# Attention block: probabilities transposed by VectorE squares and block transfers, weights reloaded by head

### Which function is being tuned?

```python
y = (x - mean) / jnp.sqrt(var + EPS)
y = y * gn_weight[None, :, None, None] + gn_bias[None, :, None, None]
y = y.reshape(b, c, s).transpose(0, 2, 1)            # s = 1024, c = 512
q, k, v = jnp.split(y @ qkv_w.T + qkv_b, 3, axis=-1) # 4 heads of 128
attn = jax.nn.softmax(jnp.einsum('bhqd,bhkd->bhqk', q, k) * scale, axis=-1)
o = jnp.einsum('bhqk,bhkd->bhqd', attn, v)
return x + (o.transpose(0, 2, 1, 3).reshape(b, s, c) @ out_w.T + out_b)
```

### What was edited?

The 32 TensorE transposes of a unit are gone. VectorE transposes each scaled tile in squares of 32x32 into a new buffer `blocks`; 16 transfers of 128 KB on SyncE's queue then put the squares in place in `turned` (SBUF to SBUF, runs of 512 bytes). ScalarE copies the high part to `turned_hi`, 2 of the 8 key chunks at a time, and GpSimd subtracts in place to leave the low part in `turned`. There is one `blocks` and one `turned`, and the 16 transfers of a unit are issued when the unit before has been attended in full. GpSimd scales all four tiles. Scores are made one unit further ahead than before. The buffers take the place of the weights: the split weights of q, k, v are stored once to DRAM, and 1.5 MB are loaded back for each head, into two slots. The output of a unit stands in another column order, which the copies of `o` undo.

```diff
-        w_hi = sb("w_hi", [P, HEADS, 3, CC, D], F32R)
-        w_lo = sb("w_lo", [P, HEADS, 3, CC, D], F32R)
+        w_now = sb("w_now", [P, 2, 2, PIECE], F32R)
...
+        blocks = sb("blocks", [P, KEYS, GROUPS, P])
+        turned = sb("turned", [P, KEYS, HALF], F32R)
+        turned_hi = sb("turned_hi", [P, KEYS, HALF], F32R)
...
+            # SyncE
+            def move_blocks(n):
+                for a in range(GROUPS):
+                    for g in range(GROUPS):
+                        sp.dma_start(
+                            turned[g * SQ:(g + 1) * SQ, :, a * P:(a + 1) * P].bitcast(F32),
+                            blocks[a * SQ:(a + 1) * SQ, :, g, :],
+                        ).then_inc(turned_landed[n % 2], DMA_DONE)
...
+                    if n < UNITS or not last:
+                        sp.wait_ge(blocks_ready, TILES * UNITS * b + TILES * (n + 1))
+                        sp.sem_inc(sp_turn, 1)
+                        sp.wait_ge(attend_done, PAIRS * (UNITS * b + n))
+                        move_blocks(n)
...
+            # GpSimd
+            def low_part(unit, i):
+                pool.wait_ge(hi_ready, PAIRS * unit + i + 1)
+                pair = slice(2 * i, 2 * i + 2)
+                pool.tensor_tensor(turned[:, pair, :], turned[:, pair, :].bitcast(F32),
+                                   turned_hi[:, pair, :].bitcast(F32), ALU.subtract).then_inc(lo_ready, 1)
...
+                    if scored:
+                        scale(ahead, 0)
+                        scale(ahead, 1)
+                    if attends:
+                        low_part(here, 0)
+                    if scored:
+                        scale(ahead, 2)
+                        scale(ahead, 3)
+                    if attends:
+                        low_part(here, 1)
...
+                    if attends:
+                        low_part(here, 2)
+                        low_part(here, 3)
...
+            # ScalarE
+            def high_part(b, n, i):
+                act.wait_ge(turned_landed[n % 2], landed_by(b, n))
+                pair = slice(2 * i, 2 * i + 2)
+                act.activation(turned_hi[:, pair, :], turned[:, pair, :].bitcast(F32), ACT.Copy).then_inc(hi_ready, 1)
...
+                    if attends:
+                        high_part(b, s, 0)
+                    if scored:
+                        exponential(ahead, 2)
+                        exponential(ahead, 3)
+                    if attends:
+                        high_part(b, s, 1)
...
+            # VectorE
+            def turn(unit, t):
+                dve.wait_ge(probs_ready, TILES * unit + t + 1)
+                dve.transpose(
+                    blocks[:, :, :, t * SQ:(t + 1) * SQ].rearrange("p k g j -> p (k g) j"),
+                    probs[:, t, :].rearrange("p (b j) -> p b j", j=SQ),
+                ).then_inc(blocks_ready, 1)
...
+            # TensorE, for s in 1..8
+                    results = list(segment(s, last))
+                    attend_pairs(s - 1, 2)
+                    while results and results[0][0] == "tv":
+                        fill(results.pop(0))
+                    if s < UNITS - 1 or not last:
+                        scores(UNITS * b + s + 1, 2)
+                        scores(UNITS * b + s + 1, 3)
+                    for result in results:
+                        fill(result)
+                    if s < UNITS:
+                        attend_pairs(s, 0)
+                        if s < UNITS - 2 or not last:
+                            begin_scores(s + 2)
```

More of the change, by code:

```diff
@@ L42 @@
 RING = 3
-HI_SLOTS = 4
 BN = 6
+PASSES = 3
+PIECE = 3 * CC * D
+QUERY = CC * D
+SCALE = float(D) ** -0.5
+DMA_DONE = 16
+LANDED = DMA_DONE * GROUPS * GROUPS
 GAMMA, BETA, QKV_B, OUT_B = 0, CC, 2 * CC, 2 * CC + 3 * HEADS
 VECTORS = OUT_B + CC
[L51 to L64, removed]
@@ L102, in results @@
[L102 to L128, removed]
@@ L129, with segment @@
[L129 to L140, removed]
+NEXT = HEADS
+FIRST_RESULTS = [("mean", 0, 0), ("variance", 0, 0), ("k", 0, 0), ("k", 0, 1), ("q", 0, 0),
+                 ("vt", 0, 0), ("vt", 0, 1), ("q", 0, 1), ("tv", 0, 0), ("tv", 0, 1)]
+def segment(s, last):
+    h = s // 2
+    if last and s >= 6:
+        return {6: [("tv", 3, 0), ("tv", 3, 1)], 7: [("project", 0, m) for m in range(CC)],
+                8: [("project", 1, m) for m in range(CC)]}[s]
+    keys = [("k", h + 1, 0), ("k", h + 1, 1), ("q", h + 1, 0)]
+    turned = [("tv", h, 0), ("tv", h, 1)]
+    if s == 0:
+        return keys
+    if s == 8:
+        return turned + [("project", 1, m) for m in range(CC)]
+    if s % 2 == 0:
+        return turned + ([("variance", 0, 0)] if s == 4 and not last else []) + keys
+    mean = [("mean", 0, 0)] if s == 3 and not last else []
+    queries = [("vt", h + 1, 0), ("vt", h + 1, 1), ("q", h + 1, 1)]
+    return mean + queries + ([("project", 0, m) for m in range(CC)] if s == 7 else [])
@@ new lines, in in_order, with two_parts, __init__, count @@
+def in_order(last):
+    return [r for s in range(9) for r in segment(s, last)]
+def two_parts(result):
+    return result[0] in ("q", "k", "tv")
+START_N = len(FIRST_RESULTS)
+START_HI = sum(map(two_parts, FIRST_RESULTS))
+BATCH_N = len(in_order(False))
+BATCH_HI = sum(map(two_parts, in_order(False)))
+assert BATCH_N % RING == 0
+class Place:
+    def __init__(self, results, n_before, hi_before):
+        self.results, self.n_before, self.hi_before = results, n_before, hi_before
+    def count(self, result):
+        return self.n_before + self.results.index(result) + 1
+    def bank(self, result):
+        return (self.count_here(result) - 1) % RING
+    def count_here(self, result):
+        first = 0 if self.results is FIRST_RESULTS else START_N
+        return first + self.results.index(result) + 1
+    def hi_count(self, result):
+        return self.hi_before + sum(map(two_parts, self.results[:self.results.index(result) + 1]))
@@ L141, in attention_program, with batch_place @@
+FIRST = Place(FIRST_RESULTS, 0, 0)
+def batch_place(b, last):
+    return Place(in_order(last), START_N + BATCH_N * b, START_HI + BATCH_HI * b)
+def attention_program(nc, x, w_qkv, w_out, vectors, w_split, out):
     ctx = ExitStack()
@@ L298, in batch @@
             def batch(b, last):
+                place = batch_place(b, last)
+                load_weights(2, START_N + BATCH_N * b)
                 if not last:
@@ L302, in batch @@
                     for c in range(CC):
-                        sp.dma_start(x_in[:, c, :], x[b + 1, c * P:(c + 1) * P, :]).then_inc(x_loaded[c], 16)
-                for half in range(2):
-                    for m in range(CC):
[L307 to L315, removed]
+                        sp.dma_start(x_in[:, c, :], x[b + 1, c * P:(c + 1) * P, :]).then_inc(x_loaded[c], DMA_DONE)
@@ new lines, in batch @@
+                for n in range(1, UNITS + 1):
+                    if n == UNITS:
+                        for m in range(CC):
+                            store(m, 0)
+                    if n < UNITS or not last:
[3 more added lines that the diff above has]
+                        move_blocks(n)
+                    if n == UNITS:
+                        for m in range(CC):
+                            load_rows(m, 0)
+                    if n == 2:
+                        load_weights(3, place.count(("q", 1, 1)))
+                    if n in (4, 6) and not last:
+                        load_weights(n // 2 + 2, place.count(("q", n // 2, 1)))
@@ L317, in _ @@
+                for m in range(CC):
+                    store(m, 1)
+                if not last:
+                    for m in range(CC):
+                        load_rows(m, 1)
             with sp.Fori(0, BATCHES - 1) as b:
@@ new lines, in high, with exponential @@
+            def high(place, result):
+                act.wait_ge(ring_ready, place.count(result))
+                if result[0] == "tv":
+                    act.activation(pair_of(result)[0], psum_of(place, result), ACT.Copy).then_inc(ring_hi, 1)
+                else:
+                    act.activation(pair_of(result)[0], psum_of(place, result), ACT.Identity,
+                                   bias=bias(result)).then_inc(ring_hi, 1)
+            def exponential(unit, t, transposed=True):
+                if transposed:
+                    act.wait_ge(blocks_ready, TILES * (unit - 1) + t + 1)
+                act.wait_ge(max_ready, TILES * unit + t + 1)
+                act.activation(probs[:, t, :], scores_of(t), ACT.Exp, bias=neg_max[:, t:t + 1],
+                               accum_out=row_sum[:, t:t + 1]).then_inc(exp_ready, 1)
@@ L444, in _ @@
             weights(1)
-            y_parts(0)
+            for c in range(CC):
+                y_part(0, c)
             for i in range(2, HEADS + 1):
@@ new lines, in _ @@
+            high(FIRST, ("q", 0, 1))
+            exponential(1, 0)
+            exponential(1, 1)
+            high(FIRST, ("tv", 0, 0))
```

(243 more changed lines are left out.)

604 lines of the change are left out of this document (200 added, 404 removed).

### What does the profiler show before the change?

How to read it: one execution, slowest core, us unless ns; L and a number is a source line. 1 busy time by engine, 2 the same in 40 slices (tenths; PEclk the granted TensorE clock), 3 DMA queues, 4 the chain that set the end, 5 groups by cost and what they waited for, 6 DMA issues and landing times.

```text
span 3354.3 us, 50290 instructions
## 1 busy us (share of the span) xinstructions
PE 3319.7 (99%) x16960; PEld 2780.8 (83%) x16960; DVE 2155.5 (64%) x3285; ACT 1553.8 (46%) x2574; POOL 535.5 (16%) x490
## 2 busy tenths in 40 slices
PE   7999999999999999999999999999999999999999
PEld 6888888888888888888888888888888888888887
DVE  6666657666566665666656666666665657656665
ACT  4544535445444444444444444444544445445443
POOL 3111201112111121111112111120111211112111
PEclk9999999999999999999999999999999999999999
DMA  3011020100101001020010200102001020010101
GB/s 113 1 42 36 4 74 1 54 24 10 67 1 69 9 18 59 1 77 1 26 52 1 77 1 26 52 1 77 1 26 52 1 77 1 26 52 1 51 1 38
DMA packets 47280, 109.04 MB, mean 33 GB/s; under 512 B 5344, under 2 KB 5344, under 8 KB 46816
## 3 DMA queue, kind: packets, MB, share of 16 engines
q1 hardware_dynamic: 46800, 104.88, 8.9%
q10 hardware_dynamic: 144, 0.01, 0.0%
HBM read 71.32 MB, written 33.55 MB: 31 GB/s over the span
## 4 chain that ended last, share of the span: by engine, by line
PE 97%; issue 2%; DVE 1%; POOL 1%; ACT 0%; DMA 0%; DVEq 0%; POOLq 0%; ACTq 0%
PE bank L676 41%; PE attended L676 21%; PE ring L676 19%; PE ring L817 10%; PE ring L836 3%; PE bank L698 1%; PE ring L698 1%; DVE rows L604 0%; DVE vt L593 0%; POOL x_in L350 0%; POOL wo_lo L366 0%; DVE bn L503 0%; DMA vec<-vectors_dram 0%; POOL w_lo L366 0%; PE bank L703 0%
## 5 line engine op out<-in xcount | busy, mean ns | idle before, releaser
L589 DVE TENSOR_TENSOR turned_lo<-ring,turned_hi 128x512 fp32r<-128x512 f32 x1024 | 676.1, 687 | 402.5 <-ACT turned_hi L424 335.8
L424 ACT ACTIVATE turned_hi<-ring 128x512 fp32r<-128x512 f32 x1024 | 595.0, 600 | 635.2 <-PE ring L836 372.4
L357 POOL TENSOR_SCALAR probs<-probs,row_scale 128x1024 f32<-128x1024 f32 x384 | 433.6, 1129 | 2573.6 <-DVE row_scale L546 2573.5
L440 ACT ACTIVATE probs<-bank,neg_max 128x1024 f32<-128x1024 f32 x512 | 572.1, 1117 | 523.1 <-DVE neg_max L540 518.4
L540 DVE TENSOR_REDUCE neg_max<-bank 128x1 f32<-128x1024 f32 x512 | 627.3, 1225 | 77.7 <-PE bank L676 38.7
L676 PE MATMUL attended<-turned_hi,v_hi 128*128 128x512 f32 x1024 | 454.6, 444 | 0.0
L817 PEld LDWEIGHTS ring<-ident,probs 128*128 128x128 f32 x3072 | 375.1, 141 | 81.3
L817 PE MATMUL ring<-ident,probs 128*128 128x128 f32 x3072 | 439.9, 272 | 0.0
L676 PE MATMUL attended<-turned_lo,v_hi 128*128 128x512 f32 x1024 | 402.6, 393 | 0.0
L676 PE MATMUL attended<-turned_hi,v_lo 128*128 128x512 f32 x1024 | 401.8, 392 | 0.0
L676 PE MATMUL bank<-k_hi,q_hi 128*128 128x512 f32 x1024 | 398.5, 389 | 0.6 <-ACT probs L440 0.6
(11 more groups left out here) (80 smaller groups left out, 4364.6 us busy)
## 6 DMA issues: line engine op xcount, KB each, us to landing
x_in<-x_dram SPq DMA_DIRECT2D x64, 512.0 KB, 6.7
rows<-x_dram SPq DMA_DIRECT2D x128, 256.0 KB, 3.8
out_dram<-rows SPq DMA_DIRECT2D x128, 256.0 KB, 2.0
probs<-w_qkv_dram SPq DMA_DIRECT2D x4, 768.0 KB, 6.9
rows<-w_out_dram SPq DMA_DIRECT2D x1, 1024.0 KB, 8.3
vec<-vectors_dram ACTq DMA_DIRECT2D x1, 12.0 KB, 3.9
```

The costliest lines, as they stand in the source:

```text
L357: pool.tensor_scalar(probs[:, t, :], probs[:, t, :], row_scale[:, t:t + 1], 1.0, ALU.mult, ALU.mult).then_inc(probs_ready, 1)
L424: act.activation(pair_of(step)[0], psum(step, n), ACT.Copy).then_inc(done, 1)
L440: act.activation(probs[:, t, :], bank[:, s:s + 2, :].rearrange("p b n -> p (b n)"), ACT.Exp, bias=neg_max[:, t:t + 1], accum_out=row_sum[: ...
L589: dve.tensor_tensor(lo, psum, hi.bitcast(F32), ALU.subtract).then_inc(free, 1)
```

### How long did it take before?

| | |
|---|---|
| time, median of three runs | 3356.23 us |
| span of the profiled execution | 3354.3 us |
| TensorE matmul busy | 3319.7 us (99%), 16960 instructions |
| VectorE busy | 2155.5 us (64%) |
| ScalarE busy | 1553.8 us (46%) |
| GpSimd busy | 535.5 us (16%) |
| granted TensorE clock | 9 tenths or more in all slices of the span |
| DMA | 109.04 MB, mean 33 GB/s |
| chain that ended last | TensorE 97% of the span |

### What was expected?

It took TensorE, busy 99% of the span, to bound the kernel; with the new serial chain an image is 6 x 27.3 + 61 = 225 us, 16 images 3,600 us. It predicted 3,580 us, between 3,340 and 3,850 us.

### What happened to the run time?

New time over old: 1.249, so slower.

The changed kernel takes 4192.24 us (median of three runs, 4186.23 to 4198.23) against 3356.23 us: the ratio is 1.249, with a 95% interval of 1.247 to 1.251, so it is 836 us slower. It lies well above the range of the prediction.

The account below looks back on a forecast made before the run.

Parts of the forecast that it names:

- The transposes taken off TensorE are worth 446 us: On TensorE, 32 transposes fewer save 3.5 us a unit, 446 us in all; waits more than give this back.
- The transfers start only after the last attend of the unit before: In each unit, a serial chain from last attend to first; TensorE has 10.9 us of other work, the chain needs more.
- The move takes 12 us: Transfers from SBUF to SBUF: 16 issues of 0.333 us are 5.3 us alone; the whole move is estimated at 12 us.
- A short unit lasts 27.3 us: Six of eight units: 12 us of move plus 15.3 us, against 19.4 us of TensorE work.
- The starts of the two pairs of attends behind the landing: After the landing in a short unit: first pair starts at 3.5 us, second at 8.3 us.
- The two units with output projections hide the chain: Two of eight units: their work hides the chain, about 30.5 us each, 61 us an image.
- VectorE stays off the path: On the chain of a unit: VectorE, like weight reloads and stores, was said to stay off it; no size given.
- its own sum, 3,600 us: Whole kernel: 6 x 27.3 + 61 = 225 us an image, 3,600 us for 16 images.

### Why was the prediction wrong?

It forecast slower and gave the cause, but 3,580 us where 4,192 were measured. Point by point:

- **The transposes taken off TensorE are worth 446 us, and waits give back more.** The second half held: TensorE had no matmul running for some 950 us, against 35 us before. The 446 us were not measured by themselves. Busy time of matmuls fell by only 77 us, from 3,320 to 3,243 us, as part of those left ran at half the clock.
- **The transfers start only after the last attend of the unit before, and so stand in each unit's chain.** Held, and it is the main cause of the outcome. With a second buffer, so that the same 16 transfers need not wait for the attends, the kernel took 3,419 us, 773 us less (its room came from keeping the output of one head only, so its result is not usable, but its work is the same). With half of the transfers left out, and so half of the bytes and of the probabilities, it took 3,535 us, 657 us less. The waits must have cost the 836 us lost and what the missing transposes gave, some 1,280 us if that is 446, an estimate; 773 of them hang on the late start of the move.
- **The move takes 12 us.** 12.3 to 13.7 us. The transfers were taken at 0.333 us an issue, as for x, which is 5.3 us for 16, and the rest left to the bytes. An issue of these is 0.62 us, and they stand 0.66 us apart. The estimate came close from the wrong part, which is luck.
- **A short unit lasts 27.3 us, 12 for the move and 15.3 from the landing to the last attend.** 30.2 us on average: 29.8, 29.8, 31.8, 29.5, 30.4 and 29.8 us for the six of one image. The step's own working gave 15.1 us for the second part, and its sum took 15.3. The starts of the two pairs of attends behind the landing held: 3.5 and 8.3 us were forecast, 3.65 and 8.2 us measured in a unit where the second part took 16.9 us. There the matmuls from the second pair on were slower: 6 attends and 12 scores took 5.99 us in the chain, not 4.1, as the clock had fallen to half in the stall. In even units the next scores waited for q, which VectorE finished behind its transposes, and in the unit with the variance 12 matmuls of projection waited for a bank and ran at half clock behind the landing (5.49 us). The prediction left out all three. Six units an image, 16 images: about 275 us.
- **The two units with output projections hide the chain and take about 30.5 us each. This is the step that failed most.** They took 39.5 and 41.0 us (first issues at 1555.83, 1595.33 and 1636.34 us), 19.5 us an image over the 61 us forecast, 312 us in all. The prediction counted TensorE's work during the move as if it could run. It could not: the three banks of the ring are emptied by VectorE, VectorE waited for exponentials, and ScalarE had these behind the high part that waits for the landing. TensorE stood 6.7 us and then ran 48 matmuls of projection behind the landing, the first 12 at half the clock: 13.72 and 13.61 us in the two units, where 48 at 0.227 us are 10.9, so an estimated 90 us of the 312 are the clock. With the order of that work changed, and the move left alone, the kernel took 3,838 us and the waits for banks with mean, variance and projections fell from 423 to 60 us.
- **VectorE stays off the path.** Wrong for the same reason: at 49% busy it is in the chain by its order.

The 275 and 312 us make 587 of the 612 us by which the forecast was short. Another 20 us are the step from its own sum, 3,600 us, to the 3,580 it stated; the rest was not traced. The gains of the single runs overlap and must not be added: both the early start (773 us) and the order (355 us) take away the same waits in front of the projections.

The half clock follows from the stalls and has a cost of its own, which is settled only in part. The mean granted clock is 0.868, and six matmuls after a stall of 5.7 us were granted 0.50 and stood 0.43 us apart, not 0.227. The Trainium skill, "TensorE: Matmul & The Clock Gate", section "HAM oscillation — how this bites in real kernels", describes waits for DMA that send TensorE back to half its clock at each tile; the trace agrees, with 0.50 granted behind the stall. With 24 added matmuls in the stalls of four of eight units the mean clock rose to 0.914 and the time to 4,226 us, as the added matmuls themselves were in the chain for 87 us; some 50 us came back, an estimate. The units with output projections had none of them, and what the clock cost there was not tried.

What the length of the move itself hangs on is settled only in part. One queue needs 9.9 us from the first to the last issue. With half of the issues on ScalarE's queue a transfer landed after 4.2 to 4.8 us and not 2.4, and in the four units of an image where both queues started together the move still took 11.5 to 13.9 us, at most 1.4 us less than before. The Trainium skill, "DMA: Bandwidth & Descriptors", section "Issuing engines are not separate DMA queues", says that more issuing engines only save the time of issue, which it calls "usually small relative to the DMA itself". The first half agrees with this run. The second doesn't for these transfers: the issue was 9.9 of 12.3 to 13.7 us. So both limits seem to lie close together, near 12 us for 2 MB. A saving of at most 1.4 us in each of 128 units is some 180 us of the 836, an estimate, so a second issuing queue alone would not have rescued the change. The kernel with two buffers didn't either, at 3,419 us against 3,356; whether it would with the other order of work was not run.

### What carries over to other kernels?

Work taken off the busiest engine is a gain only if what replaces it can start early: count the chain from the last reader of the buffer to the first reader of its next contents, and ask for a second buffer when it is longer than the other work (here its room was that of three heads' outputs, so the output projection was left without them). Then check that this other work can really run while the transfer is under way: follow each engine's order past its first wait for the landing, and count the PSUM banks that must be emptied behind it. The number of transfers is a cost of its own: with 32 halves instead of 16, the first of them started earlier, the kernel took 4,158 us, hardly less than 4,192.

### What did the runs show of the hardware that was not expected?

- An issue between SBUF buffers on 32 partitions took SyncE's queue 0.60 us with 128 runs of 512 bytes and 0.62 us with 256; an issue of 512 KB of x (128 partitions, 4 KB each) took 0.333 us in the kernel before.
- Two queues at once did not speed up the same 2 MB much: 11.5 to 13.9 us against 12.3 to 13.7 in the same units, each transfer landing after 4.2 to 4.8 us and not 2.4.
- A VectorE transpose of 128x1024 float32 in squares of 32 took 1.23 us, as long as a maximum over the same tile (1.22 us), so the transposes themselves were cheap: 4.9 us a unit on an engine that was 49% busy.
